# The last edge pass of a two-layer graph network: the order of VectorE's and TensorE's work within a group of edges

### Which function is being tuned?

```python
x = layernorm(x + L0(x))
msg_in = concatenate([x[row], edge_attr], axis=-1)            # 100000 x (128 + 32)
h = msg_in @ W1 + b1                                          # 100000 x 256
h = gelu(layernorm(h, g1, be1))
msg = h @ W2 + b2
agg = segment_sum(msg, col, num_segments=6250)
u = concatenate([x, agg], axis=-1) @ Wu + bu
u = gelu(layernorm(u, gu, beu))
x = layernorm(x + (u + x))
```

### What was edited?

VectorE's step of a group now adds the first four of the eight edge rows, then adds the node sums of the group three back, makes the one-hots of the group before and takes the reciprocal, and then adds the other four rows. TensorE makes the second four products of a group, then the transposes for the next group, the first half of the sums of the group two back, the first four products of the next group, and the second half of the sums. No instruction is added or dropped, and none changes its size.

```diff
--- before.py
+++ after.py
@@ -1268,51 +1268,59 @@
                                                    ident[:])
                     last.then_inc(s_eaT, 1)
 
-                def products(pe, k, u):
+                def products(pe, k, u, half):
 
                     g = 2 * k + u
                     pe.wait_ge(s_eaTsb, g + 1)
-                    for j in range(G):
+                    for j in range(half * G // 2, (half + 1) * G // 2):
                         if j % 2 == 0:
                             need(pe, s_s, G // 2 * g + j // 2 - 1)
                         h, q = divmod(j, P // EC)
                         nc.tensor.matmul(banks[QB[j % len(QB)]][:, 0:RW], eaT[u][q * EC:(q + 1) * EC, h, :],
                                          WQ[q * EC:(q + 1) * EC, :], start=True, stop=True).then_inc(s_q, 1)
 
-                def sum_group(pe, k, u):
+                def sum_group(pe, k, u, h):
 
                     g = 2 * k + u
-                    pe.wait_ge(s_act, 2 * g + 2)
-                    pe.wait_ge(s_hot, g + 1)
-
-                    need(pe, s_add[u], k)
-                    for h in range(HH):
-                        for j in range(G):
-                            last = nc.tensor.matmul(banks[AB[u]][:, h * WIN:(h + 1) * WIN],
-                                                    hid[u][:, j, h * P:(h + 1) * P], hot[u][:, j, :],
-                                                    start=j == 0, stop=j == G - 1)
-                    last.then_inc(s_sum[u], 1)
+                    if h == 0:
+                        pe.wait_ge(s_act, 2 * g + 2)
+                        pe.wait_ge(s_hot, g + 1)
+
+                        need(pe, s_add[u], k)
+                    for j in range(G):
+                        last = nc.tensor.matmul(banks[AB[u]][:, h * WIN:(h + 1) * WIN],
+                                                hid[u][:, j, h * P:(h + 1) * P], hot[u][:, j, :],
+                                                start=j == 0, stop=j == G - 1)
+                    if h == HH - 1:
+                        last.then_inc(s_sum[u], 1)
 
                 @block.tensor
                 def _(pe):
+                    def step(k, u, sums, more):
+                        products(pe, k, u, 1)
+                        if more:
+                            turn_edges(pe, k + u, 1 - u)
+                        if sums:
+                            sum_group(pe, k - 1, u, 0)
+                        if more:
+                            products(pe, k + u, 1 - u, 0)
+                        if sums:
+                            sum_group(pe, k - 1, u, 1)
+
                     turn_edges(pe, 0, 0)
-                    for k, u in ((0, 0), (0, 1)):
-                        products(pe, k, u)
-                        turn_edges(pe, k + u, 1 - u)
+                    products(pe, 0, 0, 0)
+                    for u in range(2):
+                        step(0, u, False, True)
+
                     @from_one(pe, NG // 2 - 1)
                     def _(k):
                         for u in range(2):
-                            products(pe, k, u)
-                            turn_edges(pe, k + u, 1 - u)
-                            sum_group(pe, k - 1, u)
-                    k = NG // 2 - 1
-                    products(pe, k, 0)
-                    turn_edges(pe, k, 1)
-                    sum_group(pe, k - 1, 0)
-                    products(pe, k, 1)
-                    sum_group(pe, k - 1, 1)
-                    sum_group(pe, k, 0)
-                    sum_group(pe, k, 1)
+                            step(k, u, True, True)
+                    for u in range(2):
+                        step(NG // 2 - 1, u, True, u == 0)
+                    for u in range(2):
+                        for h in range(HH):
+                            sum_group(pe, NG // 2 - 1, u, h)
 
                 def keep_turned(act, k, u):
                     g = 2 * k + u
@@ -1430,13 +1438,11 @@
                     start = isinstance(k, int) and k < 2
                     has = lambda n: not start or 2 * k + u >= n
 
-                    if has(3):
-                        add_sums(v, k - 2 + u, 1 - u)
-                    if has(1):
-                        hot_columns(v, 2 * k + u - 1, 1 - u)
-
                     def between():
+                        if has(3):
+                            add_sums(v, k - 2 + u, 1 - u)
                         if has(1):
+                            hot_columns(v, 2 * k + u - 1, 1 - u)
                             invert(v, k - 1 + u, 1 - u)
 
                     def scale(columns):
```

### Where does the old version spend its time?

How to read it: one execution, slowest core, us unless ns; L and a number is a source line. 1 busy time by engine, 2 the same in 40 slices (tenths; PEclk the granted TensorE clock), 3 DMA queues, 4 the chain that set the end, 5 groups by cost and what they waited for, 6 DMA issues and landing times. The chain is left out here.

```text
span 2060.1 us, 49873 instructions
## 1 busy us (share of the span) xinstructions
PE 1578.8 (77%) x14090; PEld 1195.2 (58%) x14090; DVE 1687.5 (82%) x6236; ACT 1236.2 (60%) x1890; POOL 1423.1 (69%) x1413
## 2 busy tenths in 40 slices
PE   6888888869888886756777777777777777777796
PEld 5565556656565564534556656556566556566574
DVE  6898989939899996648888888888888888888546
ACT  2788989929899896334555545545555555555313
POOL 2577777727777776557777777777777777777235
PEclk7899999959999998667888888888888888888868
DMA  4100111110011110234444444444444444444101
GB/s 115 17 14 13 15 16 14 14 20 14 13 15 15 16 14 12 70 113 132 128 125 128 128 125 131 130 124 131 124 130 128 125 130 130 125 131 131 38 16 48
DMA packets 122036, 157.44 MB, mean 76 GB/s; under 512 B 59084, under 2 KB 95137, under 8 KB 121859
## 3 DMA queue, kind: packets, MB, share of 16 engines
q0 software_dynamic: 53504, 124.22, 23.6%
q1 hardware_dynamic: 67276, 30.72, 5.7%
q10 hardware_dynamic: 1078, 0.33, 0.1%
HBM read 143.09 MB, written 12.06 MB: 75 GB/s over the span
## 5 line engine op out<-in xcount | busy, mean ns | idle before, releaser
L676 POOL DMA_INDIRECT rows<-tab_x,idx x784 | 755.7, 964 | 267.2 <-issue 234.1
L894 ACT CAST counts<-banks 128x600 bf16<-128x600 f32 x1080 | 629.2, 705 | 77.4 <-PE banks L863 73.7
L863 PE MATMUL banks<-comp_hot,lo_hot 128*128 128x300 bf16 x2160 | 461.9, 299 | 78.2 <-DVE comp_hot L903 61.2
L1279 PE MATMUL banks<-WQ,eaT 32*128 32x289 f32 x1568 | 236.4, 507 | 280.1 <-DVE s L1369 278.7
L903 DVE TENSOR_SCALAR comp_hot<-wide,comp 128x600 bf16<-128x600 f16 x1080 | 398.0, 368 | 0.4 <-issue 0.4
L676 POOL DMA_INDIRECT rows<-tab_p,idx x248 | 279.1, 1125 | 126.7 <-issue 75.3
L1369 DVE TENSOR_TENSOR s<-rows,banks 128x578 f32<-128x578 f32 x392 | 279.9, 752 | 71.5 <-DMA rows<-tab_x,idx 41.5
L1383 DVE SCALAR_TENSOR_TENSOR hid<-s,rstd,bank 128x256 f32<-128x256 f32 x784 | 337.4, 472 | 0.0
L676 POOL DMA_INDIRECT rows<-tab_h,idx x248 | 279.7, 1128 | 80.8 <-issue 75.0
L1279 PEld LDWEIGHTS banks<-WQ,eaT 32*128 32x128 f32 x1568 | 101.2, 202 | 370.2 <-DVE s L1369 356.1
L1335 ACT ACTIVATE hid<-hid 128x1024 f32<-128x1024 f32 x196 | 207.2, 1057 | 174.2 <-DVE hid L1383 174.2
(11 more groups left out here) (252 smaller groups left out, 1576.3 us busy)
## 6 DMA issues: line engine op xcount, KB each, us to landing
ebuf<-in_edge_attr SPq DMA_DIRECT2D x98, 128.0 KB
rows<-tab_x,idx POOLq DMA_INDIRECT x784
tab_x<-n_tab SPq DMA_DIRECT2D x12, 578.0 KB, 3.8
rows<-tab_p,idx POOLq DMA_INDIRECT x248, 2.5
rows<-tab_h,idx POOLq DMA_INDIRECT x248, 2.7
out<-n_y SPq DMA_DIRECT2D x12, 256.0 KB, 2.3
idx<-in_src SPq DMA_DIRECT2D x160, 4.0 KB, 1.6
tab_p<-table SPq DMA_DIRECT2D x3, 256.0 KB, 3.2
```

The lines of the kernel that those rows point to most:

```text
L676: nc.gpsimd.indirect_dma_start(out=rows[u][:, j, :], out_offset=None, in_=table[:, :], in_offset=bass.IndirectOffsetOnAxis(ap=idx[u][:, j: ...
L863: last = nc.tensor.matmul(Z[slot][:, b * 512:b * 512 + HB], lo_hot[oh][:], comp_hot[oh][:, b * HB:(b + 1) * HB], start=True, stop=True)
L894: nc.scalar.copy(to.rearrange("p (b a) w -> p b a w", b=2), of.rearrange("p b (a w) -> p b a w", w=W)).then_inc(f_act, 1)
L1279: nc.tensor.matmul(banks[QB[j % len(QB)]][:, 0:RW], eaT[u][q * EC:(q + 1) * EC, h, :], WQ[q * EC:(q + 1) * EC, :], start=True, stop=True). ...
```

### How long did it take before?

| | |
|---|---|
| time, median of 3 runs | 2058.69 us (2055.12 to 2065.61) |
| the profiled execution's own time | 2061.85 us |
| its span in the profile | 2060.1 us |
| PE busy in the span | 1578.8 us, 77% |
| VectorE (DVE) busy | 1687.5 us, 82% |
| ScalarE (ACT) busy | 1236.2 us, 60% |
| GpSimd (POOL) busy | 1423.1 us, 69% |
| mean granted TensorE clock | 0.856 |

### Did it help?

The kernel needs nearly the same time, 0.43% less.

Over 20 runs of each, the changed kernel takes 2049.95 us (2036.29 to 2061.97) and the kernel before 2059.35 us (2047.74 to 2066.18). The ratio is 0.9957, 95% interval 0.9936 to 0.9978: 9 us faster, with 4.5 to 13 us possible. The profiled execution of the changed kernel spans 2051.9 us, that of before 2060.1 us, 8.2 us apart.

A forecast was written before the change was run, and what follows sets the result against it. The prediction took GpSimd's gathers to bound the last edge pass; with nothing changed in the loop and +1 to +2 us in the tail, it forecast 2059.0 us, range 2047 to 2066.

The forecast's parts named there:

- GpSimd's gathers bound the pass, and VectorE's waits for TensorE are off the path: Last edge pass: GpSimd sets the pace; VectorE's 87 us of waits for sums and products turn into row waits, not time.
- The release of a rows buffer comes later, but early enough: Edge-pass loop: release about 2.3 us later, within the other buffer's 10.1 us of gathers, leaving 4.8 us for rows to land.
- The tail, 1 to 2 us more: Behind the last gather: the 2.3 us release delay paid once, less a 0.5 to 0.7 us products wait that goes.
- Sum: nothing in the loop: Whole last edge pass: the terms add +1 to +2 us in the tail and no time in the loop.
- contention with VectorE: Gathers in the loop: one possible source, beside late buffers, of their time above 1.26 us each; faster kernel given chance 0.13.
- All of it back would give 2038 us: Loop: 769 gathers should take 969 us and take 989; regaining all that excess would give 2038 us.

### Why was the prediction wrong?

The prediction said 2059 us and no change in the loop; the changed kernel takes 2049.95 us against 2059.35 us, ratio 0.9957 (0.9936 to 0.9978). The main cause is that GpSimd's gathers take less time in the changed kernel, 750.2 us instead of 755.7 us, as VectorE's instructions start just ahead of one less often.

- **GpSimd's gathers bound the pass, and VectorE's waits for TensorE are off the path: right.** VectorE's waits for TensorE ahead of its node sums and adds fell from 87 us to 0.9 us and its waits for rows rose from 41.5 us to 148.5 us (107 us, somewhat more than the 87 us forecast), while the gaps between gathers hardly changed (267.2 against 265.9 us in the pass). Freeing VectorE shortened no gap by itself.
- **The release of a rows buffer comes later, but early enough: right.** In the changed kernel a single gap of GpSimd ends with one of VectorE's adds, and it is 0.3 us long, an ordinary gap.
- **The tail, 1 to 2 us more: over-sized.** From the last gather's start to the end it was 141.9 us instead of 141.5 us. In the second pair of traces it was 138.1 against 142.0 us, with a granted clock of 0.79 against 0.75, so that this pair can't show the term; VectorE's last add of rows ended 7.7 us behind the last gather's start in both traces of the changed kernel, and 7.4 and 6.1 us in those of the kernel before.
- **"Sum: nothing in the loop": this step failed.** The sum put the effect on the gathers at nothing, which takes the length of a gather as a property of GpSimd alone. The row of the kernel before had a mean of 964 ns beside a median of 953 ns, and the prediction named contention with VectorE only as a way to be wrong, with a chance of 0.13 for a faster kernel. Fewer lengthened gathers were the main cause of the gain: the 784 gathers take 750.2 us instead of 755.7 us, and from the first to the last start 1001.2 us instead of 1008.0 us; a second pair of traces gave 750.1 against 756.4 us and 1000.7 against 1007.7 us. The kernel before has 25 to 33 gathers lengthened by VectorE's product (edge rows times edge attributes, both read from SBUF), by 4.1 to 4.2 us in sum, and 59 to 66 beside VectorE's one-hot instructions, 4.7 to 5.5 us; the changed kernel has 1, and 44 to 48 with 2.6 to 2.8 us.
- **"All of it back would give 2038 us": over-sized.** Of the 20 us above a steady 1.26 us per gather about 14 us are the six long gaps of GpSimd, 16.3 us in sum where ordinary gaps would be 1.8 us. They are in the changed kernel too, 15.1 us. What contention had added was 8.5 us (the 784 gathers took 755.7 us, and at the median of 953 ns would take 747.2 us), and 3.0 us of it are left.
- **Why a change of order touches this.** In the old order (node sums and one-hots ahead of the adds of rows) VectorE's step, with its waits for TensorE, was about as long as the eight gathers of a group, and it waited for rows in only 42 groups; its product met the gathers at any distance. In the new order (node sums and one-hots between the two halves of the adds) it waits about 1.5 us for the rows in every group, so its product starts at a fixed distance, mostly 0.2 to 0.35 us behind a gather's start, where it costs nothing. Moving the product shows it in the traces: with 0.87 us of VectorE copies ahead of it, hidden in that wait, the product began just ahead of a gather in 81 groups, the gathers took 759.3 us instead of 750.2 us and spanned 1010.3 us instead of 1001.2 us, and the ratio to the kernel before was 0.9991 (0.9958 to 1.0023, four runs). With the product's second operand read from PSUM, in the old order, no gather was lengthened by it and the gathers spanned 1001.6 and 1000.7 us.
- **Which part of the change did it.** With VectorE's new order alone the kernel took 2055.66 us, ratio 0.9966, gathers' span 1003.3 us. With TensorE's new order alone it took 2136.11 us, ratio 1.0359: the second half of the sums ended later, VectorE waited 149 us for them ahead of its adds, and GpSimd in turn waited for buffers. TensorE's part is harmless only because VectorE's part moved the wait off. The intervals don't separate VectorE's order alone from the whole change.

The Trainium skill, "SBUF — State Buffer", section "Who interferes with whom", says that a VectorE instruction with two SBUF inputs contends with a GpSimd instruction that reads SBUF, and that issue order decides who blocks. The traces agree for the product: a product that starts 0.05 us or more ahead adds up to 0.26 us to the gather; one that starts from 0.04 us ahead to 0.02 us behind takes up to 0.50 instead of 0.43 us itself and adds nothing to the gather; and with one operand from PSUM neither took longer.

What stays open: the traces account for 6.8 to 7 us of a gain measured as 9 us (4.5 to 13 us); of the rest, the 1.8 us ahead of the pass is scatter, since the pass began anywhere from 897.0 to 914.3 us in the traces of kernels alike up to there. Stretches that no edit touches moved with the mean granted TensorE clock: from the last gather of the pass before to the first of this one it was 95.0 us at 0.72 in the kernel before, 90.2 us at 0.77 and 95.4 us at 0.71 in the two traces of the changed kernel, and 85.6 us at 0.80 in the old order with product and one-hots reading PSUM. So a few us between two sets of timed runs need not lie in the loop.

Removing the product's lengthening in the old order gave the shorter gathers in two traces, yet ratios of 1.0002 (0.9983 to 1.0021) and 0.9988 (0.9963 to 1.0012) in 24 timed runs, where 7 us would be 0.9966. With half of the one-hots left out as well, which gives VectorE room, the ratio was 0.9940. That VectorE's lack of room in the old order holds the gain back in some executions is one explanation, and the clock outside the loop is another; no trace decides between them. What is shown is therefore the cause of the shorter loop in the traces; that it is also the cause of the whole gain in the timed runs is argued. How one-hots, with a single SBUF tensor and a scalar column, lengthen a gather was not taken apart.

### What carries over to other kernels?

When an engine runs without gaps and its mean instruction is longer than its median, look at what the other engines start just ahead of the long ones: the excess times the count is the most that is to be gained (here 8.5 us over 784 gathers, of which 5.5 us came back). Spare time on an engine off the path can be worth something: an engine that waits in every round for the one that sets the pace starts at a fixed distance from it, and so their instructions meet in the same way each time; where they meet can be chosen by moving the wait or the work behind it. And an order that moves a producer's work later goes in only together with the consumer's order that can stand it: here one half alone cost 3.6%.

### What did the runs show of the hardware?

- A VectorE `tensor_tensor` with two f32 SBUF operands (128x256) lengthens an indirect gather that starts 0.05 to 0.28 us after it by 0.02 to 0.26 us. When it starts from 0.04 us ahead of the gather to 0.02 us behind it, the gather keeps its 953 ns and the `tensor_tensor` takes up to 496 ns instead of 425. With one operand from PSUM both effects are gone, at nearly the same duration (420 against 425 ns).
- VectorE's one-hots (128x128, f32 from bf16 in SBUF) lengthen gathers by less, 0.02 to 0.14 us; from f32 in PSUM by nothing, but they take 342 instead of 297 ns.
- Six times in the pass, ahead of every 112th gather, GpSimd has a gap of 2.2 to 2.9 us that nothing in the profile ended, as in this row of the kernel before. They stand at the same gathers in all eleven traces.

```profile
1201.87 0.95 POOL L676 DMA_INDIRECT rows<-tab_x,idx  x1 [2.65 <-issue]
```
